# Graph attention layer: TensorE's order of tail work in a tile's first three groups

### What is the reference?

```python
z = _ln(x, ln1_g, ln1_b)
q, k, v = z @ Wq + bq, z @ Wk + bk, z @ Wv + bv          # 8 heads of 64
scores = einsum('ehd,ehd->eh', q[row], k[col]) * scale + bias
p = exp(scores - segment_max(scores, row)[row])
alpha = p / segment_sum(p, row)[row]
att = segment_sum(alpha[:, :, None] * v[col], row) @ Wo + bo
x = x + att
z = _ln(x, ln2_g, ln2_b)
ff = silu(z @ W1 + b1) @ W2 + b2
return _layernorm(x_in + x + ff)
```

### What was edited?

The order of TensorE's work in stages 0, 1 and 2.

`out_proj` of the tile before moves from the end of stage 2 to the front of the next tile's stage 0, and the first half of `down` moves there too, both ahead of the first `sum_d`. In stages 0, 1 and 2 the second `sum_d` comes ahead of `turn_sum`, which now stands between it and `turn_scores`. `turn_att` moves ahead of `sum_v(3)` of stage 1. One row of the second half of `down` (stage 0) and one row of the second half of `up` (stage 2) move ahead of `sum_v(3)`. Stage 3 keeps its order.

```diff
-            def up(k, a):
+            def up(k, a, rows=range(HT // 2)):
...
-            def down(k, a):
+            def down(k, a, rows=range(HT // 2)):
...
             def body(t, stage):
+                if stage == 0:
+                    with pe.If(t > 1):
+                        pe.reg_add(projected, projected, 1)
+                        out_proj(pe.snap(projected))
+                        with pe.If(t > 2):
+                            pe.reg_add(oldest, oldest, 1)
+                            down(pe.snap(oldest), 0)
+                    pe.nop()
                 if stage == 1:
                     with pe.If(t > 1):
                         pe.reg_add(older, older, 1)
                         turn_z2(pe.snap(older))
                     pe.nop()
                 sum_d(0)
+                if stage < 3:
+                    sum_d(1)
                 if stage == 0:
                     with pe.If(t > 0):
                         turn_sum()
-                    sum_d(1)
                     turn_scores()
                     with pe.If(t > 0):
                         sum_v(0)
                         sum_v(1)
                         sum_v(2)
+                        with pe.If(t > 2):
+                            down(pe.snap(oldest), 1, range(1))
                         sum_v(3)
-                        with pe.If(t > 2):
-                            pe.reg_add(oldest, oldest, 1)
-                            down(pe.snap(oldest), 0)
                     with pe.If(t > 2):
-                        down(pe.snap(oldest), 1)
+                        down(pe.snap(oldest), 1, range(1, HT // 2))
                     pe.nop()
-                else:
-                    if stage == 1:
-                        with pe.If(t > 0):
-                            turn_sum()
-                    else:
-                        turn_sum(stage == 2)
-                    sum_d(1)
+                if stage == 1:
+                    with pe.If(t > 0):
+                        turn_sum()
                     turn_scores()
                     sum_v(0)
                     sum_v(1)
                     sum_v(2)
+                    with pe.If(t > 0):
+                        turn_att(t)
                     sum_v(3)
-                if stage == 1:
                     with pe.If(t > 1):
                         up(pe.snap(older), 0)
+                    pe.nop()
                 if stage == 2:
+                    turn_sum(True)
+                    turn_scores()
+                    sum_v(0)
+                    sum_v(1)
+                    sum_v(2)
                     with pe.If(t > 1):
-                        up(pe.snap(older), 1)
-                if stage == 1:
-                    with pe.If(t > 0):
-                        turn_att(t)
-                if stage == 2:
-                    with pe.If(t > 0):
-                        out_proj(t)
+                        up(pe.snap(older), 1, range(1))
+                    sum_v(3)
+                    with pe.If(t > 1):
+                        up(pe.snap(older), 1, range(1, HT // 2))
+                    pe.nop()
+                if stage == 3:
+                    turn_sum()
+                    sum_d(1)
+                    turn_scores()
+                    for pair in range(PAIRS):
+                        sum_v(pair)
...
+            out_proj(NT - 1)
             turn_sum()
```

More of the change, by code:

```diff
@@ L1226, in _ @@
             pe.wait_ge(S["ng_out"], 16)
-            groups, now, ahead, count, older, oldest = (pe.alloc_register(f"pe_{n}") for n in ("groups", "now", "ahead", "count", "older", "oldest"))
+            groups, now, ahead, count, older, oldest, projected = (pe.alloc_register(f"pe_{n}") for n in ("groups", "now", "ahead", "count", "older", "oldest", "projected"))
+            pe.reg_mov(projected, 0)
             pe.reg_mov(older, 0)
@@ L1295, in turn_z2 @@
                 last.then_inc(S["z2_turned"], 1)
-            def up(k, a):
-                if a == 0:
+            def up(k, a, rows=range(HT // 2)):
+                if a == 0 and rows[0] == 0:
                     pe.wait_ge(S["z2_sb"], k)
-                for m in range(a * HT // 2, (a + 1) * HT // 2):
+                for m in (a * HT // 2 + row for row in rows):
                     for c in range(KT):
@@ L1304, in up @@
                                          z2T[:, c * P:(c + 1) * P], start=c == 0, stop=c == KT - 1)
-                last.then_inc(H_DONE[a], 1)
-            def down(k, a):
-                pe.wait_ge(H_READY[a], k)
+                if rows[-1] == HT // 2 - 1:
+                    last.then_inc(H_DONE[a], 1)
+            def down(k, a, rows=range(HT // 2)):
+                if rows[0] == 0:
+                    pe.wait_ge(H_READY[a], k)
                 if a == 0:
                     pe.wait_ge(S["y_taken"], k)
-                for m in range(a * HT // 2, (a + 1) * HT // 2):
+                for m in (a * HT // 2 + row for row in rows):
                     last = pe.matmul(y_ps[:, :], hT[:, m * P:(m + 1) * P], W2_sb[:, m, :], start=m == 0, stop=m == HT - 1)
-                if a == 1:
+                if a == 1 and rows[-1] == HT // 2 - 1:
                     last.then_inc(S["y_done"], 1)
             def body(t, stage):
+                if stage == 0:
[6 more added lines that the diff above has]
+                    pe.nop()
                 if stage == 1:
```

### What did one profiled run look like?

The page is one execution under the profiler, slowest core; times in us unless marked ns, Lnnn a source line. Parts: engine busy times, 40 slices in busy tenths (PEclk is TensorE's granted clock), DMA queues, the critical chain, the costliest instruction groups (busy, mean ns, idle before and its releaser), DMA issues.

```text
span 3920.4 us, 82087 instructions
## 1 busy us (share of the span) xinstructions
PE 3010.1 (77%) x18783; PEld 2323.4 (59%) x18783; DVE 2742.4 (70%) x6413; ACT 1743.3 (44%) x6426; POOL 2629.0 (67%) x2550
## 2 busy tenths in 40 slices
PE   4477778777776776476878878887888888888888
PEld 3344444444444443466767767776777777777775
DVE  9877777777777776465667767677767676766765
ACT  0011211211121111355666666766666666666664
POOL 0077777777777777677767777776766666666660
PEclk5577777767776777788989999998999999999999
DMA  6032322332232223766778778778687777777770
GB/s 257 34 85 73 86 73 76 79 84 75 73 85 76 74 74 85 268 236 230 239 267 280 240 273 276 268 258 283 223 270 253 267 257 267 251 261 262 239 252 29
DMA packets 273795, 719.21 MB, mean 183 GB/s; under 512 B 83219, under 2 KB 83411, under 8 KB 273510
## 3 DMA queue, kind: packets, MB, share of 16 engines
q0 software_dynamic: 211776, 585.54, 45.2%
q1 hardware_dynamic: 61990, 133.38, 11.2%
HBM read 717.02 MB, written 72.96 MB: 202 GB/s over the span
## 4 chain that ended last, share of the span: by engine, by line
PE 28%; POOL 19%; issue 18%; DVE 10%; DMA 9%; ACT 7%; DVEq 5%; ACTq 2%; POOLq 1%; SPq 0%; PEld 0%; PEldq 0%
POOL records L385 15%; PE bank L1245 11%; DMA records<-region_c,pos_i 7%; ACT region_c L667 6%; PE bank L1303 5%; PE bank L1313 5%; POOL region_a L498 3%; DVEq L235 2%; PE bank L1288 2%; PE bank L1263 2%; DVE region_c L929 2%; DVE region_c L779 2%; DVE region_c L878 2%; PE bank L1273 1%; DMA region_a<-kv,cols 1%
## 5 line engine op out<-in xcount | busy, mean ns | idle before, releaser
L498 POOL DMA_INDIRECT region_a<-kv,cols x1160 | 1344.1, 1159 | 518.7 <-issue 439.1
L385 POOL DMA_INDIRECT records<-region_c,pos_i x1024 | 1036.2, 1012 | 530.1 <-issue 516.1
L667 ACT ACTIVATE region_c<-region_a,pr 128x64 f32 x4640 | 1154.8, 336 | 33.3 <-issue 33.3
L929 DVE TENSOR_TENSOR region_c<-region_a,region_c 128x1024 f32 x580 | 674.9, 1221 | 345.1 <-issue 242.0
L1245 PE MATMUL bank<-ident,region_c 128*128 128x128 f32 x4640 | 646.8, 299 | 281.5 <-DVE region_c L929 281.4
L1245 PEld LDWEIGHTS bank<-ident,region_c 128*128 128x128 f32 x4640 | 613.2, 199 | 311.3 <-issue 293.3
L1263 PE MATMUL bank<-ident,region_c 128*128 128x128 f32 x4640 | 571.5, 277 | 75.9 <-ACT region_c L667 75.9
L1263 PEld LDWEIGHTS bank<-ident,region_c 128*128 128x128 f32 x4640 | 519.8, 144 | 109.3 <-ACT region_c L667 109.3
L1189 PE MATMUL bank<-region_c 64*128 64x64 f32 x2048 | 335.1, 329 | 208.8 <-issue 187.0
L1189 PEld LDWEIGHTS bank<-region_c 64*128 64x128 f32 x2048 | 316.8, 241 | 295.2 <-issue 267.4
L597 ACT COPY region_c<-region_a 128x64 f32 x128 | 32.3, 253 | 1014.0 <-DMA records<-region_c,pos_i 1014.0
(11 more groups left out here) (160 smaller groups left out, 3285.0 us busy)
## 6 DMA issues: line engine op xcount, KB each, us to landing
region_a<-srcT SPq DMA_DIRECT2D x128, 256.0 KB
region_a<-kv,cols POOLq DMA_INDIRECT x1160, 5.7
region_a<-hiT SPq DMA_DIRECT2D x128, 128.0 KB
x_rows<-region_c SPq DMA_DIRECT2D x32, 512.0 KB
records<-region_c,pos_i POOLq DMA_INDIRECT x1024
kv<-region_a SPq DMA_DIRECT2D x32, 512.0 KB
records<-region_c SPq DMA_DIRECT2D x32, 480.0 KB, 14.7
region_a<-in_x_dram SPq DMA_DIRECT2D x32, 256.0 KB
```

The source lines that it names most:

```text
L385: pool.indirect_dma_start(records, bass.IndirectOffsetOnAxis(ap=pos_i[j % 2][:, s:s + 1], axis=0), rec_w[j % 2][:, s, :], None).then_inc(S ...
L498: pool.indirect_dma_start(KV[r][:, s, :], None, kv, bass.IndirectOffsetOnAxis(ap=cols[r][:, s:s + 1], axis=0), bounds_check=L - 1, oob_is_ ...
L667: last = act.activation(vw[:, s, of], v_part[:, s, C + hd * D:C + (hd + 1) * D], ACT.Copy, scale=pr[:, s + 1, hd:hd + 1])
L929: last = dve.tensor_tensor(prods[:, of, :], kv_in[:, of, 0:C], q.unsqueeze(1).broadcast_to([P, 2, C]), ALU.mult)
```

### How long did it take before?

| | before |
|---|---|
| time, median of 3 runs | 3915.0 us |
| profiled execution: its time, its span | 3922.13 us, 3920.4 us |
| mean granted TensorE clock | 0.839 |
| TensorE busy (matmul) | 3010.1 us, 77% |
| VectorE busy | 2742.4 us, 70% |
| GpSimd busy | 2629.0 us, 67% |
| ScalarE busy | 1743.3 us, 44% |
| the chain that ended last: PE, POOL, issue, DVE, DMA, ACT | 28, 19, 18, 10, 9, 7% |

### Did it help?

New time over old: 1.0435, so slower.

The changed kernel took 4087.2 us (median of 8 runs, 4081.0 to 4094.2) against 3915.7 us before: a ratio of 1.0435, interval 1.0421 to 1.045. It is 171 us slower, some 5.9 us for each of the 29 tiles that have all of the tail work. The prediction was 3963 us, 3890 to 4005: the right side, a third of the size.

What follows compares the result with a forecast made beforehand. The prediction took one chain shared by TensorE and VectorE as the bound, with VectorE becoming the limit in the later groups. A loss of about 1.7 us over 29 tiles, 50 us, gave 3963 us, range 3890 to 4005.

Steps and rivals of the forecast that it cites:

- The front's length and the first softmax: Tile's start: projection and half the down work take 9 us, first sum 6.5 us late, first scores some 4 us late.
- the late turn: Accumulator's turn behind the second sum of products: VectorE rescales before its softmax, so the softmax is held another 1 to 1.5 us.
- the repayment: Later groups of a tile: TensorE regains time, VectorE limits; second group 3.5 us late, third 2.6, fourth about 2.5.
- The last step of the sum: Whole kernel: tiles of three groups lose about 1 us; 29 tiles at about 1.7 us make 50 us.
- The room at the front: TensorE's idle at a tile's start: some 2.5 us left between its group-count read and VectorE's first half of products.
- The other side, faster: Front starts early enough that VectorE doesn't limit: TensorE's chain 3 to 4 us a tile shorter, about 3810 us; chance 0.22.

### Why was the prediction right in direction and wrong in size?

**Main cause.** The change is slower because the projection and the first half of the down work now stand ahead of the tile's first sums of products and start late. TensorE's sequencer first reads the tile's group count, and while it reads nothing is issued: 5.2 us of idle in one tile, 123.5 us in all ahead of the projection. The engine then starts at half its clock (granted 0.50, the 1.2 GHz level) and needs 9.1 us for this front, and in that tile the sums start 8.2 us after the products they could have started on. With the front as the only change the kernel took 4021.8 us against 3916.5 for the kernel before beside it, which is 105 of the 171 us; with the front's work put back to its old places and everything else kept it took 3918.7 us, so nothing of the loss was left. With the read moved behind the third group, so that the front follows the last V sum at once, 146 us came back (3941.4 us), while the same move of the read in the kernel before changed nothing (3921.5 us against 3917.6).

**The front's length and the first softmax: nearly right.** I had estimated 9 us for the front, the first sum 6.5 us late, first scores 4 us late, and 1 to 1.5 us more because VectorE's rescaling waits for the accumulator's turn, which now stands behind the second sum (the late turn); so 5 to 5.5 us at the first softmax. In the means of 27 tiles, counted from the start of the products, the first sum started 7.5 us later than before, the first scores 4.9 us and the softmax 6.1 us, so 1.2 us for the late turn. Measured from the last softmax of one tile to the first of the next: 23.8 us against 17.7 in tiles of five groups, and 22.4 against 17.1 in tiles of four, so 6.1 and 5.3 us.

**The step that failed: the repayment.** I forecast the second group "3.5 us late, third 2.6, fourth about 2.5", so about 3 us given back in the later groups. Measured, the lateness stays: from the first softmax to the fourth it is 6.1, 5.7, 5.6 and 6.2 us in the tiles of five groups, 5.3, 5.7, 5.4 and 6.0 in the tiles of four. 29 tiles at 5.9 us are the 171 us. The last step of the sum was off as well: of the 29 tiles 27 have four groups or more and two have three, so 2.5 us and 1 us make a mean of 2.4 us and some 70 us in all, not 1.7 and 50. Three things stood against the repayment:

- The clock. The delay moved TensorE's waits to other places, 2.8 us ahead of the second group's sums and 4.4 us ahead of the fourth's. The granted clock in the sums behind them was 0.51 and 0.53, the 1.2 GHz level, and the two sums of the second group took 5.4 us in place of 3.8. The forecast has no term for a cold start there. With idle transposes in these waits the clock was 1.00, first to second group took 16.1 us in place of 17.0 or 17.1, third to fourth 16.4 or 16.3 in place of 17.0, and the kernel 4054.4 us: 33 us. The Trainium skill (TensorE: Matmul & The Clock Gate, What's actually happening) says that "the default state is throttled, and activity releases the throttle"; this trace agrees, with 0.50 in the projection behind the read and 1.00 in the down work right behind it.
- The late turn, in the later groups too. I had priced it at the first softmax only. With the front as the only change, the second to the third softmax took 12.3 us, against 13.2 and 13.4 before; with late turn and moved pieces beside the front it took 13.1, and with the turn alone put back 12.6 and 12.8. VectorE's rescaling in the third group, in the kernel with the front alone and then in the changed one:

```profile
2790.84 0.70 DVE L948 TENSOR_TENSOR bank<-bank,pr 128x512 f32<-128x512 f32 x1 [1.08 <-PE bank L1274]
```

```profile
2838.23 0.70 DVE L948 TENSOR_TENSOR bank<-bank,pr 128x512 f32<-128x512 f32 x1 [2.59 <-PE bank L1274]
```

- VectorE's own order. None of the kernels came below 16.1 us from the first softmax to the second and 16.3 from the third to the fourth, warm or cold; before they were already 16.7 to 17.4 and 16.4. So in these runs no more than 1.3 us was had in the one and 0.1 us in the other, though TensorE's part had become shorter by the work that moved to the front. The wait for TensorE at the fourth group's softmax in the kernel before was no room: it covered VectorE's own time. Timeline of the kernel before:

```profile
2781.40 0.63 PE L1253 MATMUL bank<-fold,region_c 128*128 128x32 f32 x4 [0.46 <-ACT region_c L640]
...
2782.20 0.22 DVE L975 TENSOR_TENSOR sc<-bank,region_c 128x64 f32<-128x64 f32 x1 [1.10 <-PE bank L1253]
```

The same softmax in the kernel with the idle transposes, where the scores were done 1.1 us ahead of it, in place of 0.2 us:

```profile
2825.41 0.63 PE L1254 MATMUL bank<-fold,region_c 128*128 128x32 f32 x4 [0.46 <-ACT region_c L640]
...
2827.17 0.23 DVE L975 TENSOR_TENSOR sc<-bank,region_c 128x64 f32<-128x64 f32 x1 [1.00 <-issue]
```

Nearly the same gap stands there, released by TensorE in the one and by VectorE's own issue in the other; so it is in each of 25 tiles of the two kernels.

With the front alone, some of the repayment did come: 5.2 us late at the first softmax and 3.2 at the fourth in tiles of five groups, 6.1 and 4.5 in tiles of four. So 2.0 and 1.6 us were to be had in place of about 3, and the changed kernel lost these too.

**The room at the front: too large.** I counted 2.5 us between the end of TensorE's read and the first half of products, from a read that ends 0.7 to 1.0 us after VectorE's. In one tile of the changed kernel it ended 1.8 us after VectorE's, and the front's first matmul started only 1.0 us ahead of that half.

**The late turn: right as a mechanism, and dependent on the front.** With the turn put back between the sums the kernel took 4042.0 us, so the late turn costs 45 us beside the front; without the front, the late turn and the moved pieces (the turn of the attention rows, one down row and one up row ahead of the last V sum) together changed nothing (ratio 1.0001, 0.9989 to 1.0014).

**The other side, faster: not reached.** I had said that the time ends faster, about 3810 us, if the front starts early enough that VectorE doesn't limit. With the front started right behind the V sum the loss shrank to 0.6%, but it did not turn into a gain: late turn, cold sums and VectorE's order were still there. Which of them holds the rest was not tried.

**Open.** The moved pieces seem to cost 20 us beside the front, from the difference of two runs (4042.0 us with front and pieces, 4021.8 us with the front alone); the cause was not looked for. Nor were the two parts of the front's late start tried apart: the wait for the read (123.5 us of idle) and the cold start behind it (177.4 us for the projection's matmuls in place of 115.2). The moved read ended both at once.

### What carries over to other kernels?

An idle stretch in an engine's row is room for work only from the moment its sequencer can issue: look for register reads in it first, and move them away before the work is moved in. Price the moved work at the clock that the engine has there, and the work behind every wait that the move creates at the clock after that wait. When a delay is to be repaid later, check that the stage that should repay it is bound by the engine that got shorter; a wait put down to another engine can sit on top of one's own issue time and vanish without a gain.

### What did the runs show of the hardware?

A count read into a register of TensorE's sequencer consists of two reads in a row, the pointer (`n_groups_ptr`) and then the count (`n_groups`), which took 1.8 and 1.0 us in the median (at most 4.9 and 2.8) in 31 of the 32 tiles of the changed kernel; TensorE's matmuls stood idle meanwhile, 5.2 us in one tile. The Trainium skill (Runtime: NRT & Kernel Launch, The ~15µs preamble/postamble breakdown) gives about 1.3 us for register loads at a launch. Here a single read was of that order in the median, but one tile's pair took 4.3 us, with the core's DMA engines 0.94 busy in the stretch.

Behind a wait of 2.8 us, with a short turn of 0.66 us ahead of the wait, TensorE's next sums ran at a granted clock of 0.51, the 1.2 GHz level. Idle transposes that nobody reads made the kernel 33 us faster than without them.
